# Last two token tiles of an attention and feed-forward kernel: per-tile signals, root on ScalarE, store on two queues

**Profiler page.** How to read it: one execution, slowest core, us unless ns; L and a number is a source line. 1 busy time by engine, 2 the same in 40 slices (tenths; PEclk the granted TensorE clock), 3 DMA queues, 4 the chain that set the end, 5 groups by cost and what they waited for, 6 DMA issues and landing times.

```text
span 173.0 us, 2538 instructions
## 1 busy us (share of the span) xinstructions
PE 164.4 (95%) x790; PEld 132.8 (77%) x790; DVE 125.0 (72%) x258; ACT 99.4 (57%) x163; POOL 79.8 (46%) x88
## 2 busy tenths in 40 slices
PE   6999998999999999999999999999999999999960
PEld 2877575757988885888888888888888888899950
DVE  1349999999999997992537989672499975341651
ACT  2260699011125319646479975768999987773320
POOL 2008699999998994980201442203008610000221
PEclk9999999999999999999999999999999999999997
DMA  4999993010000000000000000000000100000021
GB/s 122 342 288 416 314 273 97 0 30 35 0 0 4 0 0 2 0 0 4 2 0 0 0 4 0 32 29 0 4 0 2 63 0 0 0 0 4 0 99 34
DMA packets 8271, 9.51 MB, mean 55 GB/s; under 512 B 896, under 2 KB 6336, under 8 KB 8256
## 3 DMA queue, kind: packets, MB, share of 16 engines
q1 hardware_dynamic: 7824, 8.86, 16.2%
q10 hardware_dynamic: 432, 0.45, 0.8%
HBM read 8.23 MB, written 1.07 MB: 54 GB/s over the span
## 4 chain that ended last, share of the span: by engine, by line
PE 72%; POOL 13%; DVE 5%; issue 5%; ACT 2%; POOLq 1%; DVEq 0%; ACTq 0%
PE psum L852 44%; PE psum L812 9%; PE psum L811 6%; POOL kv0a L426 5%; POOL xs_b L414 4%; POOL xs_a L414 3%; PE psum L888 2%; PE psum L903 2%; PE psum L828 2%; PE psum L777 1%; DVE prod_a L606 1%; DVE xs_a L606 1%; DVE tok L591 1%; PE psum L797 1%; PE psum L775 1%
## 5 line engine op out<-in xcount | busy, mean ns | idle before, releaser
L852 PE MATMUL psum<-hidden,wr 128*128 128x512 f32 (+1 forms) x312 | 67.6, 372 | 0.0
L852 PEld LDWEIGHTS psum<-hidden,wr 128*128 128x128 f32 x312 | 54.2, 189 | 9.7
L665 DVE TENSOR_TENSOR hidden<-ring,hidden 128x512 fp32r<-128x512 f32 x36 | 27.0, 764 | 23.3 <-ACT hidden L552 23.3
L532 ACT ACTIVATE ring<-psum,scales 128x512 f32<-128x512 f32 x44 | 29.8, 688 | 18.7 <-PE psum L852 18.3
L552 ACT ACTIVATE hidden<-ring 128x512 fp32r<-128x512 f32 x44 | 26.7, 630 | 2.7 <-DVE ring L659 2.2
L426 POOL TENSOR_TENSOR kv<-tok,k 128x512 f32<-128x512 f32 x16 | 16.7, 1070 | 19.1 <-PE psum L812 16.8
L625 DVE TENSOR_REDUCE y<-qy 128x64 f32<-128x512 f32 x32 | 20.7, 672 | 0.1
L616 DVE TENSOR_TENSOR qy<-psum,tok 128x512 f32<-128x512 f32 x32 | 20.8, 676 | 0.0
L432 POOL TENSOR_TENSOR hidden<-ring,hidden 128x512 fp32r<-128x512 f32 x8 | 11.9, 1487 | 18.7 <-ACT hidden L552 18.7
L392 POOL TENSOR_SCALAR rstd<-mv 128x4 f32<-128x4 f32 (+1 forms) x9 | 2.5, 276 | 36.3 <-DVE mv L698 29.9
L812 PE MATMUL psum<-kv,toep 128*128 128x256 f32 x64 | 19.0, 379 | 0.0
(11 more groups left out here) (92 smaller groups left out, 237.8 us busy)
## 6 DMA issues: line engine op xcount, KB each, us to landing
w<-in_w SPq DMA_DIRECT2D x4, 704.0 KB, 8.5
toep<-lags_out SPq DMA_DIRECT2D x8, 256.0 KB, 5.5
tok<-in_x SPq DMA_DIRECT2D x4, 256.0 KB, 2.9
xT<-in_xT SPq DMA_DIRECT2D x3, 256.0 KB, 6.1
out_x<-tok SPq DMA_DIRECT2D x3, 256.0 KB, 2.5
spec<-in_spec SPq DMA_DIRECT2D x1, 385.0 KB, 5.1
xT<-in_xT SPq DMA_DIRECT2D x2, 128.0 KB, 3.9
out_x<-tok SPq DMA_DIRECT2D x2, 128.0 KB, 2.5
```

The source lines that it names most:

```text
L532: nc.scalar.activation(ring_of(b), src, func, scale=scale).then_inc(act_ready, 1)
L665: v.tensor_tensor(t[:, 1, b[2], :], ring_of(b), t[:, 0, b[2], :].bitcast(F32), ALU.subtract)\
L852: ins = nc.tensor.matmul(out, wt, xt, start=(i == 0), stop=(i == len(todo) - 1))
```

**Old kernel.**

| what | us |
|---|---|
| time, median of 3 runs (174.58 to 175.46) | 174.63 |
| span of the profiled execution, first to last instruction | 173.0 |
| TensorE busy | 164.4 (95%) |
| VectorE busy | 125.0 (72%) |
| ScalarE busy | 99.4 (57%) |
| GpSimd busy | 79.8 (46%) |

**Computes.**

```python
def _layernorm(x, axis=-1, eps=1e-05):
    m = jnp.mean(x, axis=axis, keepdims=True)
    v = jnp.var(x, axis=axis, keepdims=True)
    return (x - m) / jnp.sqrt(v + eps)
...
    def _L0_ffn_ref(x, w1_w, w1_s, w2_w, w2_s, h1_w, h1_s, h2_w, h2_s, w3_w, w3_s):
        def _tlin(x, w, s):
            return jnp.einsum('bsi,oi->bso', x, w) * s
        h = jax.nn.silu(_tlin(x, w1_w, w1_s)) * _tlin(x, w2_w, w2_s)
        h = jax.nn.gelu(_tlin(h, h1_w, h1_s), approximate=False)
        h = jax.nn.gelu(_tlin(h, h2_w, h2_s), approximate=False)
        return _tlin(h, w3_w, w3_s)
    x = L0_attn_u
    x = _layernorm(x + _L0_attn_ref(...), axis=-1)
    x = _layernorm(x + _L0_ffn_ref(x, ...), axis=-1)
    return x
```

**Modification.** For the last two tiles (unit 3): the signal of the last down product is given for each tile by itself, and the residual and the statistics wait for their own tile; ScalarE computes sqrt(var + eps) (`zroot`) and VectorE its reciprocal (`zrec`) in place of GpSimd's addition and power; a one-column root (`zpre`) stands behind ScalarE's last Gelu; its tile 0 is stored from SyncE's queue and tile 1 from ScalarE's. The per-tile signals hold for unit 4 too; its root and store stay as they were.

```diff
@@ -66,8 +66,8 @@
     3 @14; ztr 1 @0; up 3 0 @36; up 3 1 @25; up 3 2 @71; up 3 3 @40; hid 1 2 0 @3; hid 1 2 1 @6; hid 1 2 2 @2;
     hid 1 2 3 @5; hid 1 3 0 @1; hid 1 3 1 @7; hid 1 3 2 @3; hid 1 3 3 @0; hid 2 2 0 @4; hid 2 2 1 @6; hid 2 2 2
     @2; hid 2 2 3 @5; hidh 0 0 @1; hidh 1 0 @7; down 2 @3; downt 1 0 @04; hidh 1 1 @6; ztr 2 @2; hidh 1 2 @5;
-    downt 1 1; hidh 1 3 @1; downt 1 2; hidh 0 1 @7; downt 1 3; hidh 0 2 @3; hidh 0 3 @6; downt 0 0 @25; downt 0
-    1-3
+    downt 1 1; hidh 1 3 @1; downt 1 2; hidh 0 1 @7; downt 1 3; downt 1 4; hidh 0 2 @3; hidh 0 3 @6; downt 0 0 @25; downt 0
+    1-4
 """
 DVE_ORDER = """
     qkve 0-1; kk; qkve 2-3; mul 0 3; mul 0 1-2; mulx 0 2; mul 0 0; mulx 0 1; mulx 0 3; qkve 4-8; mulx 0 0; qkve
@@ -81,7 +81,7 @@
     qy 3 6; ys 3 6; qy 3 7; w3s; ys 3 7; zres 0; zbn 0; nrm1 0; lo 1 1 0-2; res 3; lo 1 1 3; bn 3; x1l 2; lo 2 1
     0-3; gate 0 2 0-1; x1l 3; gate 0 2 2; lo 0 2 0; gate 0 2 3; zres 1; gate 0 3 0; lo 0 2 2; zbn 1; lo 0 3 0;
     gate 0 3 1-2; nrm1 1; gate 0 3 3; lo 0 3 2; lo 1 2 0-2; lo 1 3 0; lo 1 2 3; lo 1 3 1-3; lo 2 2 0-3; zres 2;
-    zbn 2; nrm1 2; zres 4; zbn 4; nrm1 4; zres 3; zbn 3; nrm1 3
+    zbn 2; nrm1 2; zres 4; zbn 4; nrm1 4; zres 3; zbn 3; zrec 3; nrm1 3
 """
 ACT_ORDER = """
     xrev 0-3; spe 0-3; xrev 4; k2 0; wsum 0; wround 0; wsum 1-3; wround 1-3; wflag; k2 1-2; yT 0; nrm 0; yT 1;
@@ -93,13 +93,13 @@
     2 0; act 0 2 3; hi 0 2 1; act 0 3 0; hi 0 2 2-3; act 0 3 1; hi 0 3 0; act 0 3 2-3; act 1 2 0; hi 0 3 1-3; hi
     1 2 0; act 1 2 1-2; hi 1 2 1; act 1 2 3; hi 1 2 2; act 1 3 0; hi 1 3 0; hi 1 2 3; act 1 3 1; hi 1 3 1; act 1
     3 2; hi 1 3 2; act 1 3 3; hi 1 3 3; act 2 2 0; hi 2 2 0; act 2 2 1; hi 2 2 1; act 2 2 2; hi 2 2 2; act 2 2
-    3; hi 2 2 3; acth 0 0; acth 1 0; z 2; acth 1 1-3; acth 0 1-3
+    3; hi 2 2 3; acth 0 0; acth 1 0; z 2; acth 1 1-3; acth 0 1-3; zpre; zroot 3
 """
 POOL_ORDER = """
     add 0 1; add 0 0; addx 2 1 0; addx 2 0 0; kv 0 0-1; add 1 0; kv 0 2-6; add 1 1; addx 2 1 1; kv 0 7; addx 2 1
     2; addx 2 0 1; kv 1 0; addx 2 0 2; kv 1 1-7; kv 2 0-3; rs 0; kv 2 4-7; addx 3 0 0-2; addx 3 1 0-1; rs 1;
     addx 3 1 2; kv 3 0-2; lop 0 0 1; lop 0 0 3; kv 3 3-7; rs 2; lop 0 1 1; lop 0 1 3; zrs 0; rs 3; lop 0 2 1;
-    lop 0 2 3; zrs 1; lop 0 3 1; lop 0 3 3; zrs 2; zrs 4; zrs 3
+    lop 0 2 3; zrs 1; lop 0 3 1; lop 0 3 3; zrs 2; zrs 4
 """
 
 
@@ -173,6 +173,7 @@
         w = sb("w", [P, NW])
         idft = sb("idft", [P, 2, P])
         ones = sb("ones", [P, 1])
+        eps, sqrt_of_one = sb("eps", [P, 1]), sb("sqrt_of_one", [P, 1])
         halves = sb("halves", [P, CT])
         stats = sb("stats", [P, 2, CHUNKS, CT, nc.vector.BN_STATS_DIM])
         mv = sb("mv", [P, 2, CHUNKS, CT, nc.vector.BN_AGGR_DIM])
@@ -279,6 +280,7 @@
         wflag_ready = sem("wflag_ready")
         stored = sem("stored")
         zeros_ready = sem("zeros_ready")
+        root_ready, rstd2_ready, table_ready = sem("root_ready"), sem("rstd2_ready"), sem("table_ready")
 
         def full(eng, s, which=0):
 
@@ -366,9 +368,12 @@
                         toeplitz(i, 1)
             for u in [s[1] for s in dve_steps if s[0] == "nrm1"]:
                 c, lo, hi = UNITS[u]
-                sp.wait_ge(norm1_ready, norm1_tiles(u))
+                if ("zrec", u) in nth:
+
+                    hi -= 1
+                sp.wait_ge(norm1_ready, norm1_tiles(u) - (UNITS[u][2] - hi))
                 sp.dma_start(a["out"][c][:, lo:hi, :], tiles(c)[:, lo:hi, :]).then_inc(stored, 16)
-            sp.wait_ge(stored, 16 * len(UNITS))
+            sp.wait_ge(stored, 16 * (len(UNITS) + 1))
 
 
         @block.gpsimd
@@ -379,6 +384,7 @@
             g.memset(halves[:], -0.5).then_inc(const_ready, 1)
             g.memset(lags[:, 0:P - 1], 0.0).then_inc(const_ready, 1)
             pool.wait_ge(const_ready, 4)
+            g.memset(eps[:], EPS).then_inc(const_ready, 1)
             g.affine_select(out=ident[:], in_=ident[:], compare_op=ALU.not_equal, fill=1.0, base=0,
                             pattern=[[-1, P]], channel_multiplier=1).then_inc(const_ready, 1)
 
@@ -567,6 +573,18 @@
                         full(act, ("ztr", u - 2))
                     nc.scalar.activation(z[:, u % 2, lo * P:hi * P], src[:, lo * P:hi * P], ACT.Copy,
                                          scale=s3[:, 0:1]).then_inc(z_ready, 1)
+                elif s[0] == "zpre":
+
+                    act.wait_ge(const_ready, 6)
+                    nc.scalar.activation(sqrt_of_one[:], ones[:], ACT.Sqrt, bias=eps[:, 0:1]).then_inc(table_ready, 1)
+                elif s[0] == "zroot":
+                    u = s[1]
+                    c, lo, hi = UNITS[u]
+                    act.wait_ge(mv1_ready, zbn_tiles(u))
+                    nc.scalar.activation(rstd[:, 1, c, 0, lo:hi], mv[:, 1, c, lo:hi, 1], ACT.Sqrt, bias=eps[:, 0:1])\
+                        .then_inc(root_ready, 1)
+                    act.wait_ge(norm1_ready, norm1_tiles(u))
+                    act.dma_start(a["out"][c][:, hi - 1, :], tiles(c)[:, hi - 1, :]).then_inc(stored, 16)
 
 
         @block.vector
@@ -674,8 +692,8 @@
                 elif s[0] == "zres" and UNITS[s[1]][0] == LAST:
                     u = s[1]
                     _, lo, hi = UNITS[u]
-                    full(dve, ("downt", u - LAST, KB - 1))
                     for b in range(lo, hi):
+                        full(dve, ("downt", u - LAST, KB - 1 + b - lo))
                         t = tiles(LAST)[:, b, :]
                         v.tensor_tensor(t, psum[:, bank["downt", u - LAST, 0][b - lo], 0:P], t, ALU.add)\
                             .then_inc(zres_ready, 1)
@@ -690,16 +708,24 @@
                     u = s[1]
                     c, lo, hi = UNITS[u]
                     before = zbn_tiles(u) - (hi - lo)
-                    dve.wait_ge(zres_ready, zres_no(u))
                     for i in range(lo, hi):
+                        dve.wait_ge(zres_ready, zres_no(u) - (hi - 1 - i if c == LAST else 0))
                         v.bn_stats(stats[:, 1, c, i, :], tiles(c)[:, i, :]).then_inc(stat1_ready, 1)
                     for i in range(lo, hi):
                         dve.wait_ge(stat1_ready, before + i - lo + 1)
                         v.bn_aggr(mv[:, 1, c, i, :], stats[:, 1, c, i, :]).then_inc(mv1_ready, 1)
+                elif s[0] == "zrec":
+                    u = s[1]
+                    c, lo, hi = UNITS[u]
+                    dve.wait_ge(root_ready, nth["zroot", u])
+                    v.reciprocal(rstd[:, 1, c, 1, lo:hi], rstd[:, 1, c, 0, lo:hi]).then_inc(rstd2_ready, 1)
                 elif s[0] == "nrm1":
                     u = s[1]
                     c, lo, hi = UNITS[u]
-                    dve.wait_ge(rstd1_ready, nth["zrs", u])
+                    if ("zrs", u) in nth:
+                        dve.wait_ge(rstd1_ready, nth["zrs", u])
+                    else:
+                        dve.wait_ge(rstd2_ready, nth["zrec", u])
                     for i in range(lo, hi):
                         t = tiles(c)[:, i, :]
                         v.tensor_scalar(t, t, mv[:, 1, c, i, 0:1], rstd[:, 1, c, 1, i:i + 1],
@@ -814,7 +840,7 @@
                 elif s[0] == "ytr":
                     c = s[1]
                     pe.wait_ge(y_ready, upto("ys", c))
-                    pe.wait_ge(const_ready, 5)
+                    pe.wait_ge(const_ready, 6)
                     out = into(s)
                     for b in range(CT):
                         ins = nc.tensor.transpose(out[:, b * P:(b + 1) * P], y[:, c % 2, b, :], ident[:])
@@ -877,13 +903,14 @@
                     waits = [(1, LAST, k) for k in range(KB)]
                     products(out[:, cut], pairs, exact, waits).then_inc(made["hidh"], 1)
                 elif s[0] == "downt":
-                    _, half, k = s
+                    _, half, part = s
+                    k = min(part, KB - 1)
                     if k == 0:
                         into(s, 0)
                         into(s, 1)
                         pe.wait_ge(w3s_ready, 1)
                     pe.wait_ge(last_ready, nth["acth", half, k])
-                    for i in range(CT // 2):
+                    for i in range(CT // 2) if part < KB - 1 else (part - KB + 1,):
                         tokens = slice(half * HW + i * P, half * HW + (i + 1) * P)
                         ins = nc.tensor.matmul(psum[:, bank["downt", half, 0][i], 0:P], last[:, k, tokens], w3s[:, k, :],
                                                start=(k == 0), stop=(k == KB - 1))
```

**Predicted.** TensorE bounds the kernel up to the last hidden blocks; the change acts behind that, in a serial tail. Terms of 0.2, 0.65 and 0.15 us sum to 1.0 us off, giving 173.6 us, range 173.1 to 174.3.

**After the run.** Run time went up by 0.59%.

The changed kernel took 175.98 us (median of 6, 175.79 to 176.35) against 174.68 us before: a ratio of 1.0059, interval 1.0036 to 1.0082. It was slower by 1.3 us, where 1.0 us less had been forecast. Measured a second time, in ten more executions, the same kernel took 174.68 us against 174.67 us, a ratio of 1.0003 (0.9983 to 1.0023). So there are two questions: where the first measurement's 1.3 us came from, and where the forecast gain went in both.

What follows compares the result with a forecast made beforehand.

Steps and rivals of the forecast that it cites:

- A signal for each of the last two tiles in place of one for both: Serial tail, behind the last down products: VectorE starts earlier and still finds the second tile ready; 0.2 us off.
- Root on ScalarE, reciprocal on VectorE: Tail, last statistics to first normalisation: 1.14 us by way of GpSimd becomes 0.5, so 0.65 us off.
- The table load in idle time: ScalarE, behind the last Gelu: the 1.28 us table load and warm-up end by about 167.3 us and cost nothing.
- The store: End of the kernel: each queue moves half the bytes, but most of the landing is fixed; 0.15 us off.
- The strongest way to the slow side: Last store, ScalarE's queue: landing after 3.9 us instead of 2.5 gives 175.0 us; chance of over 0.5% slower 0.04.
- The start: Start of the kernel: the additional memset and semaphores stand off the path.

**Why the prediction was wrong.**

The main cause: the tail's gain is real but doesn't reach the end. TensorE jumps over its unused Else branch behind its last product, for 3.3 to 3.9 us, and 0.7 to 1.3 us after the jump a fetch of 16 KB of instructions holds one of the sixteen DMA engines for 0.9 to 1.7 us; the last stores' packets on that engine go behind it. TensorE's end did not move with the change, and when the changed kernel was measured again, its fetch was over at 171.47 us where the kernel before had 171.52. The earlier stores just wait longer for it: fifteen engines were done at 170.53 us instead of 171.46, the last packet left at 172.16 instead of 172.19 (the records don't name the engine of a packet; that one engine is held is read from the eight packets of each store that begin only as the fetch ends). With the Else branch taken out of both kernels the kernel before took 173.93 us and the changed one 173.07, 0.86 us less; with it, measured in the same session, both took 174.7 (ratio 1.0003, interval 0.9983 to 1.0023). It is the fetch and not the jump: in one traced execution of the changed kernel with its two new buffers placed behind all others, the jump lasted 3.8 us, but the fetch began at 171.05 us, after the last store packet (170.49), and that execution took 173.05 us. The recorded 175.98 us, 1.3 more than the 174.68 of the kernel before, is the sum of two things: a late start of 1.5 us, which ten later executions of the same kernel did not have, and the tail's gain of 0.9, of which the fetch took 0.6 back.

- **A signal for each of the last two tiles in place of one for both: right.** It was put at 0.2 us, from two matmul records of 0.11 us each. VectorE's first addition came 1.76 us behind the begin of the last products instead of 1.98, and waiting tile by tile shortened the residual and statistics by another 0.1.
- **Root on ScalarE, reciprocal on VectorE: right, slightly too large.** Taking GpSimd out between the last statistics and the normalisation was put at 0.65 us and gave 0.58: 0.56 us instead of 1.14. The root on two columns took 0.29 us, where 0.20 had been taken from another small activation, the reciprocal 0.17.
- **The table load in idle time: right.** ScalarE's table load and its one-column warm-up root were held to cost nothing behind the last Gelu. The load ran from 167.36 to 168.64 in the first measurement, the warm-up was done at 168.94 and the statistics at 169.56.
- **The store: the step that failed.** The landing was held to be mostly fixed behind the issue, 2.5 us, with 0.15 us to win by halving the bytes of a queue; so a store issued earlier would have landed earlier by as much. It was not fixed: the last store landed in 3.1 to 3.4 us on ScalarE's queue when it met the fetch, and in 1.6 when it didn't; from the end of the last normalisation to the end of the span it was 3.54 and 3.78 us in the two measurements of the changed kernel, instead of 2.95. Where no fetch is met, the term is nearly right: without the Else branch this stretch is 2.03 us in the changed kernel and 2.11 in the kernel before, 0.08 less. The trace of the kernel before held the sign: nearly all of the last store had moved by 171.5 us and single packets trickled until 172.2, behind one packet of the instruction queue. The median landing of five stores hid this.
- **The strongest way to the slow side: right in kind, wrong in reason.** A late landing of the last store on ScalarE's queue, idle since 8 us, had been priced at 175.0 us; the repeated measurement came near it with 174.68. The queue is not the cause: with the second store put on SyncE's queue too, the kernel took 174.84 us, and without the Else branch the store landed in 1.6 us from ScalarE's queue.
- **The start: an event that no step had.** The added memset and semaphores were held to stand off the path, and nothing contradicts that. In the first measurement the issues of two loads, on two queues at once, took 1.6 us instead of 0.4, and the last products began 1.54 us late. The kernel before with only the two new buffers declared (174.38 us) did not show it, nor did the changed kernel in ten later executions. In the profiled execution the start's 1.54 us, less 0.91 at the tail, and 0.59 more behind it make the 1.2 us by which the span grew. The six times of that measurement lie within 0.6 us of each other, so all of them probably had the late start, but only one was traced; what made it stays open.

The Trainium skill states in Runtime: NRT & Kernel Launch, section Instruction fetch mechanics, that engines refill their instructions in blocks of 16 KiB over a DMA queue of their own, and that a taken branch beyond the blocks at hand must wait for a fetch. The traces agree: one q8 packet of 16 KB begins 1.0 us into each of the seven traced jumps and is over before the jump ends, another follows the jump, and the taken branch lasts 3.32 us against 0.09 for the one not taken. The same skill gives about 108 ns for a compare-and-branch in Advanced Engine Details and Errata, section Control Flow Timing; that fits the 90 ns of the branch at 58 us and not the jump over the Else body.

Not shown: that the seven slower executions of the changed kernel with its new buffers behind all others (174.7 to 175.2 us, against three at 172.9 to 173.1) all met the fetch. The one traced execution of the three did not meet it, which fits.

**What to carry to other kernels.**

Before pricing an earlier store at the end, look at what the last store waits for: bulk data that is long gone and a trickle of single packets is a sign that one DMA engine is held, and then an earlier issue may only wait longer, as here. Find what is tied to another engine's end (here a jump over an unused branch) and remove that first; taking out the branch was worth 0.7 us by itself and made the change worth 0.9. A difference that is already there in the first microseconds, ahead of all that the change does, is to be measured again before it is explained.
